# Score products in two halves of 64 source positions, and a rotation ahead of the features to states

**Trace summary.** One profiled execution on the slowest core, in us unless ns is written; L12 is line 12 of the kernel. 1 busy time (PEld: TensorE's weight loads), 2 busy tenths in 40 slices (PEclk: granted clock), 3 DMA queues, 4 the chain that ended last, 5 costly groups with the idle time before them and its releaser, 6 DMA issues.

```text
span 4628.8 us, 178465 instructions
## 1 busy us (share of the span) xinstructions
PE 4389.0 (95%) x70336; PEld 2834.3 (61%) x70336; DVE 3846.5 (83%) x6716; ACT 3176.3 (69%) x7560; POOL 1986.9 (43%) x1676
## 2 busy tenths in 40 slices
PE   1899999999999999999999999999999999999999
PEld 0566666666665666666666666666666666666666
DVE  6888888888888888888888888888888888888886
ACT  3676677676676666776676776777767667767675
POOL 2443344443445333444344454433444344444334
PEclk9999999999999999999999999999999999999999
DMA  3333323333223333233332233332233332233322
GB/s 112 95 119 103 98 69 98 121 117 97 95 71 107 119 103 98 71 96 121 112 99 96 73 108 121 107 99 82 84 114 119 103 98 70 97 121 112 98 83 77
DMA packets 364242, 460.89 MB, mean 100 GB/s; under 512 B 15267, under 2 KB 277667, under 8 KB 362915
## 3 DMA queue, kind: packets, MB, share of 16 engines
q1 hardware_dynamic: 363622, 450.86, 30.2%
HBM read 413.05 MB, written 37.75 MB: 97 GB/s over the span
## 4 chain that ended last, share of the span: by engine, by line
PE 85%; DVE 6%; issue 5%; ACT 2%; DMA 1%; SPq 1%; DVEq 0%; ACTq 0%; POOL 0%
PE bank L1087 30%; PE bank L1117 9%; PE four L1180 6%; PE bank L1237 5%; PE four L1258 5%; PE four L1136 5%; PE four L1251 5%; PE four L1250 5%; PE four L1145 4%; PE bank L1162 3%; PE bank L1152 3%; DVE ld L846 2%; ACT ld L545 1%; PE four L1096 1%; DVE arena L830 1%
## 5 line engine op out<-in xcount | busy, mean ns | idle before, releaser
L545 ACT ACTIVATE ld<-ld,gw 128x128 f32<-128x128 f32 x3072 | 936.0, 389 | 57.3 <-POOL ld L472 53.5
L1087 PE MATMUL bank<-x_hi,w_hi 128*128 128x512 f16 x2304 | 878.9, 381 | 7.1 <-DVE yc L1027 5.3
L1087 PE MATMUL bank<-x_lo,w_hi 128*128 128x512 f16 x2304 | 876.5, 380 | 0.0
L1087 PE MATMUL bank<-x_hi,w_lo 128*128 128x512 f16 x2304 | 875.8, 380 | 0.0
L487 POOL TENSOR_TENSOR state<-state,dec 128x256 f32<-128x256 f32 x256 | 162.0, 633 | 1160.0 <-PE four L1145 1150.4
L846 DVE TENSOR_TENSOR ld<-bank,ld 128x512 f32<-128x512 f32 x768 | 492.8, 683 | 168.3 <-PE bank L1117 168.2
L472 POOL TENSOR_SCALAR_AFFINE_SELECT ld<-ld 128x1024 f32<-128x1024 f32 x384 | 433.2, 1136 | 461.7 <-DMA ld<-cum_all 461.7
L1117 PE MATMUL bank<-arena 64*32 64x128 f32 x32768 | 596.2, 276 | 35.8 <-DVE arena L819 18.8
L560 ACT ACTIVATE sig<-bank,scales 128x512 f32<-128x512 f32 x256 | 175.8, 687 | 547.6 <-PE bank L1087 547.3
L1117 PEld LDWEIGHTS bank<-arena 64*32 64x32 f32 x32768 | 485.5, 107 | 86.5 <-issue 60.1
L819 DVE SCALAR_TENSOR_TENSOR arena<-four,scales,cshare 128x512 f32<-128x512 f32 x512 | 381.0, 744 | 163.5 <-PE four L1180 163.5
(11 more groups left out here) (169 smaller groups left out, 8938.0 us busy)
## 6 DMA issues: line engine op xcount, KB each, us to landing
ld<-cum_all SPq DMA_DIRECT2D x384, 512.0 KB, 4.2
ecum<-ecum_all SPq DMA_DIRECT2D x256, 256.0 KB
arena<-cum_all SPq DMA_DIRECT2D x128, 512.0 KB, 6.6
xn<-in_u_dram SPq DMA_DIRECT2D x32, 1024.0 KB, 10.4
res<-in_u_dram SPq DMA_DIRECT2D x128, 256.0 KB, 5.6
out_dram<-res SPq DMA_DIRECT2D x128, 256.0 KB, 2.1
arena<-in_w_in_dram SPq DMA_DIRECT2D x4, 1216.0 KB, 8.9
wo<-in_w_out_dram SPq DMA_DIRECT2D x1, 2048.0 KB
```

The source lines that it names most:

```text
L545: e = nc.scalar.activation(v, v, ACT.Exp, bias=gw[:, 2 * i + b, h:h + 1])
L1087: m = mm(bank[:, :], w[:, k, c0:c0 + P], x[:, k, :], start=(k == 0 and i == 0), stop=(k == KD - 1 and i == 2))
```

**Timings so far.**

| | before |
|---|---|
| time, median of 3 runs (lowest to highest) | 4619.97 us (4616.38 to 4631.64) |
| the profiled execution: time, span | 4630.63 us, 4628.8 us |
| granted TensorE clock, mean share of full speed | 0.99 |
| busy: TensorE matmul, its weight loads | 95%, 61% |
| busy: VectorE, ScalarE, GpSimd | 83%, 69%, 43% |
| chain that ended last: TensorE, VectorE, issue, ScalarE | 85%, 6%, 5%, 2% |
| score products, line 1117: records, busy | 32768, 596.2 us |
| rotation, line 1180: records, busy | 2048, 389.5 us |
| features to states, line 1162: records, busy | 4096, 175.5 us |

**Reference program.**

```python
xn = _layernorm(x)
x = x + mixer(xn) + ffn(xn)

# mixer
proj = einsum('bsd,kd->bsk', xn, W_in)      # z, x, B, C, dt, A, trap, angles
Bm, Cm = rot(_rms(B_raw, Bn_w) + B_bias), rot(_rms(C_raw, Cn_w) + C_bias)
A = minimum(-softplus(dd_A), -A_FLOOR); dt = softplus(dd_dt + dt_bias)
trap = sigmoid(trap_raw); g = 1 - 0.5 * trap
a = g * exp(A * dt) + 0.5 * trap
def step(h, inp):                           # scanned over the 4096 tokens
    h = a_t * h + x_t * (g * dt * Bm)_t
    y = einsum('bhpn,bhn->bhp', h, C_t) + D * x_t
y = y * silu(z)
return einsum('bsk,dk->bsd', y, W_out)

# ffn
h = relu((xn @ Win + bin_)[..., None] * W1 + b1)
return (einsum('btmh,mh->btm', h, W2) + b2) @ Wout + bout
```

**Patch.**

`products` splits the 128 source positions of a score block into two weight tiles of 64 columns where it had four of 32. Each output goes to the same place as before. In `main`, the second rotation of the next group (`rotate(it, g + 1, 0, 1)`) is issued before the features to states (`to_heads(it, g - 1)`) and their wait.

```diff
@@ products
-                            for part in range(0, T, T // 4):
-                                m = mm(cbank[j ^ b][part:part + T // 4, (2 * q + j) * T:(2 * q + j + 1) * T],
-                                       bh[r, g % 2, q, tok + part:tok + part + T // 4], ch[r, g % 2, q, tok:tok + T],
+                            for part in range(0, T, T // 2):
+                                m = mm(cbank[j ^ b][part:part + T // 2, (2 * q + j) * T:(2 * q + j + 1) * T],
+                                       bh[r, g % 2, q, tok + part:tok + part + T // 2], ch[r, g % 2, q, tok:tok + T],
                                        start=True, stop=True, skip_group_check=True)
@@ main
+                    if g + 1 < NG:
+                        rotate(it, g + 1, 0, 1)
                     if g:
                         pe.wait_ge(gate_ok.sem, gate_ok.at(it, g + 1))
                         to_heads(it, g - 1)
-                    if g + 1 < NG:
-                        rotate(it, g + 1, 0, 1)
                     outputs(it, 2 * g + 1)
```

**Predicted.** The prediction took TensorE to bound the kernel, busy 95% of the span. From 4620 us it took 45 us for the instruction stall and 20 us for the moved rotation, giving 4555 us, range 4500 to 4615.

**After the run.** Change in run time: -1.3%.

The changed kernel takes 4561.58 us (median of 4 runs, 4557.27 to 4563.67) against 4618.18 us for the kernel before beside it. The ratio is 0.9871, 95% interval 0.985 to 0.9893, so the change saves 57 us, 1.3%. The profiled span fell from 4628.8 to 4560.4 us, by 68 us, which is more, because the profiled execution of the kernel before (4630.63 us) was 12 us slower than its median.

What follows compares the result with a forecast made beforehand.

Steps and rivals of the forecast that it cites:

- Main cause: Score calls ahead of the second block's outputs: fewer instructions there cut TensorE's idle wait for instructions not yet arrived; 45 us.
- The stall: TensorE's idle time inside the second block's outputs, 66.3 us over 31 turns: about two thirds, 45 us, should vanish.
- VectorE would not become the new wait: Rotation issued earlier: VectorE gets the rotated bias some 0.6 us earlier, which keeps it from becoming the new wait.
- The move: Rotation straight behind the projection, sharing its 128x128 tile: 0.1 us less in each of 224 groups, about 20 us.
- Larger tiles on the array: Score products in halves: a call stays at about 1.07 us, the 512 calls give between -20 and +20 us.
- The way to slower: Score calls: four large tiles overlap worse, 1.28 instead of 1.14 us, +72 us, 4690 us; slower by over 0.3%: 0.10.

**Why the prediction was right.**

The prediction was 4555 us, from 4620, by 45 us of an instruction stall and 20 us of a moved rotation; 4561.58 us was measured. Total and main cause held; two of its sizes and one of its steps did not, and one cost, the clock, was not in it.

**Main cause, confirmed.** In each turn of the loop (one chunk) TensorE ran out of instructions and stood idle in the outputs of the second block, 66.3 us over 31 turns, until about 13 us behind the loop's first record. The halves take 128 instructions out of the two score calls ahead of that point. Shown by halves in the first group alone: with 2 of 16 score calls changed, and no move, the kernel took 4555.27 us, 63.5 us less than before, and the stall in the outputs was gone; pauses of 17.3 us in all were left further on, and 15.5 us of the gain is another wait, at the first score call behind the back edge. With halves in the other seven groups alone the stall stayed (60.2 us) and the kernel took 4589.89 us. What ties it to the fetch is the instruction count, and the packets that bring instructions: in the kernel before and in the one with the first group halved TensorE paused at the 460th instruction of the loop, in the first within the outputs, in the second within a later score call, and each of 126 pauses at this count or 257 instructions behind it, in four kernels, ended 1.22 to 1.63 us after a packet of 256 instructions was done.

**The stall, undersized.** I had said that two thirds of it, 45 us, would vanish and the rest would show later. In the changed kernel all 66.3 us went: in the turn read it reaches that instruction 15.7 us behind the loop's first record, where in the kernel before the wait had ended after 13.3. The rest did show later, as forecast, where only the first group was halved: 17.3 us of pauses behind the old place.

**The clock, a cost that the sum left out.** The stall also lowered TensorE's granted clock. Three turns of the kernel before, each with the same pause of 2.48 us (columns: stretch, its us, busy us and instructions of TensorE's matmuls, its weight loads, VectorE, ScalarE and GpSimd, granted clock, DMA share, GB/s):

```profile
554.06:694.28 140.22, 135.91 (x2198) 87.92 (x2199) 117.86 (x209) 98.42 (x237) 61.32 (x52) 1.00 0.32 100
1398.29:1540.06 141.77, 137.39 (x2198) 88.72 (x2199) 118.86 (x209) 98.42 (x236) 60.73 (x52) 0.99 0.30 99
1540.07:1682.98 142.91, 138.69 (x2198) 89.58 (x2199) 118.76 (x209) 98.53 (x237) 60.44 (x52) 0.98 0.30 98
```

In the first the clock stayed at 2.4 GHz; in the others it was at 1.2 GHz for a while, and the same work took TensorE 1.5 and 2.8 us longer. In 15 of 30 turns it fell, each time within 1.5 us of the end of a pause, and TensorE was busy for 137.7 us in these turns, for 136.0 in the other fifteen: some 26 us in all, an estimate. In the changed kernel it fell in none of 30 turns, with the halves alone in 3. So by this estimate the stall cost about 92 us and not 66.

**VectorE would not become the new wait: this step failed.** I argued that the earlier rotation, which gives VectorE the rotated bias sooner, keeps VectorE ahead. It made no visible difference: with the halves alone, the rotation where it was, TensorE waited for VectorE 38.9 us at the outputs and 21.5 us at the rotation, with both edits 40.9 and 19.9. VectorE takes the statistics of the next chunk's input in the second and third group, in its fixed order, and that input is still on its way when it gets there. The kernel before waited 11.9 us for it, in 6 cases. The changed kernel's VectorE, by the view of waits and one place in its timeline:

```profile
DVE stats L781 <- DMA xn<-in_u_dram: 87.0, 32, 6.7
```

```profile
2231.12 1.29 DVE L781 BATCH_NORM_STATS2 stats<-xn 128x6 f32<-128x512 f32 x2 [2.55 <-DMA xn<-in_u_dram]
2232.32 0.42 DVE L785 BATCH_NORM_AGGREGATE mv<-stats 128x2 f32<-128x6 f32 x2
2232.66 0.75 DVE L819 SCALAR_TENSOR_TENSOR arena<-four,scales,cshare 128x512 f32<-128x512 f32 x1
```

In the turn shown TensorE comes to the outputs of the second group 16.6 us behind the loop's first record, for 21.1 in the turn of the kernel before that starts at 2248.70 us, and then waits for what VectorE has not done: the rotation at 2233.47 us starts 0.61 us late behind this L819, VectorE's step that scales the rotated result. TensorE's waits for VectorE at the rotation, the outputs and the features rose by 18.3, 16.7 and 5.1 us, 40 us together. The turn of the kernel before in which the stall was shortest, 0.56 us, shows the same thing without any change of code:

```profile
2119.10 0.42 PE L1145 MATMUL four<-arena,state 64*32 64x128 f32 x8 [0.56 <-issue]
...
2129.04 0.39 PE L1180 MATMUL four<-trig_h,rot 98*128 98x256 f16 x2 [1.06 <-DVE arena L819]
...
2133.00 0.64 PE L1136 MATMUL four<-ld,arena 128*32 128x128 f32 x16 [0.56 <-DVE ld L846]
```

**The sum came out close because errors cancelled.** That it is within 7 us is luck. The stall gave 21 us more than forecast and the move 8 less. The clock gave some 26 us, and a wait of 18.8 us for VectorE at the score products went away; neither was counted. Waits for VectorE took back 40 us. TensorE's busy time fell by 30 us (4389.0 to 4358.8), most of it the clock by that estimate. These terms overlap and don't add exactly to the 57 us of the medians, nor to the 68 us between the two profiled executions, of which the one before was 12 us slower than its median.

**The move, oversized.** I expected 0.1 us in each of 224 groups, 20 us. The count was wrong: the order changes in six of the eight groups of a chunk, 192 in all, which makes 19 us. The trace has 1.15 us for 1.25 from the projection's last matmul to the outputs, as forecast, but with the move alone the kernel took 4607.05 us for 4618.82, 11.8 us less, and on top of the halves it brought 12.7 (4574.24 to 4561.58). On top of the halves TensorE's busy time fell by 22.2 us (4381.0 to 4358.8), but its idle time rose by 10.1 (191.5 to 201.6). Where the rest went with the move alone is not shown; TensorE's wait for VectorE at the outputs did not grow there (24.3 us for 24.2).

**Larger tiles on the array, no gain.** I expected -20 to +20 us for all 512 calls. A call got 0.04 us shorter, but where the products with the carried state (64x32 tiles) run just ahead of it the pair got 0.10 us longer (1.41 for 1.31). Half of the calls stand so, which makes some 15 us more in all, an estimate from these single groups. The way to slower that I had named, tiles that overlap worse, did not come.

**Settled and open.** That the stall is a wait for instructions, and that the change removed it, is shown. Why the block comes so late was not tried. In the turn that starts at 2248.70 us its packet takes only 1.13 us, but starts 10.65 us behind the loop's first record (8.8 to 11.3 over the turns). In that stretch the DMA engines are full: the kernel before, in the 3.4 us ahead of the pause, in the pause itself and behind it (columns as above):

```profile
2256.00:2259.40 3.40, 3.40 (x37) 1.60 (x36) 3.40 (x6) 3.10 (x10) 1.09 (x1) 1.00 1.10 249
2259.40:2262.00 2.60, 0.12 (x8) 0.03 (x4) 0.19 (x1) 0.96 (x2) 0.79 (x1) 1.00 1.04 382
2262.00:2264.00 2.00, 2.00 (x16) 1.54 (x15) 1.51 (x3) 0.00 (x0) 1.56 (x3) 0.66 1.06 397
2264.00:2266.00 2.00, 2.00 (x66) 1.56 (x66) 0.00 (x0) 1.88 (x6) 1.92 (x2) 0.50 0.93 322
```

The chunk's loads of decay factors, input and residual are issued there, so that the fetch queues behind them is likely, but only argued. Fillers to put the instructions back settled nothing: 128 no-operations a turn left no instruction in the trace (145697, as without them), and 128 semaphore increments slowed the queue itself (5010.69 us).

**What to carry to other kernels.**

Idle time put down to issue, at the same instruction in each turn of a loop and with no dependence to explain it, is a cost of instruction count: count the instructions from the loop's start, and thin out the dense stretches ahead of that place, not the whole loop. Here 2 of 16 calls were enough, and halves in all of them, without the move, were 19 us slower than halves in those two (4574.24 against 4555.27); 14.0 us of that is a wait at the first score call behind the back edge, which halves in those two alone do not have. A pause can cost clock as well as its own length. And before pricing a removed stall in full, look for the load that hid behind it: here the next chunk's input took back a good part.

**What the runs showed of the hardware that was not expected.**

- TensorE went on 1.22 to 1.63 us after the packet with its next 256 instructions was done, in each of 126 pauses.
- The length of a pause alone did not decide whether the clock fell. In the table of stretches above TensorE's granted clock goes from 1.00 to 0.50 of full speed (2.4 to 1.2 GHz) behind 2.48 us of idle time, and the score call there took 1.96 us for 1.15; another turn with a pause of 2.48 us kept its clock. The pauses were 1.66 to 3.03 us in the 15 turns in which it fell and 0.56 to 2.54 us in the 15 in which it stayed.
- A second wait for issue, at the first score call behind the back edge, seems to hang on where the loop ends. Over 30 turns it was 15.5 us before, 18.3 with the move alone, 16.1 in the changed kernel, 20.0 with the no-operations in it, and 14.0 with halves in all groups and no move. It was 2.1 us, in a single case, with halves in the last seven groups, and nothing with the first group halved or with the semaphore increments. The loops of the last three are shorter than that of the kernel before by 7, 1 and 7 times 128 instructions, those of the other five by 0 or 8 times 128. That is a pattern in eight kernels, not a proof.
- A semaphore increment in TensorE's queue is not free: 5 or 6 of them add 0.54 to 0.68 us between two matmuls (0.76 to 0.90 us for 0.216), some 0.11 us each.
